# Two banks for the n gate's sums, the n input ahead of the score spread, and one copy for both lanes' chain counts

**Trace summary.** One profiled execution on the slowest core, in us unless ns is written; L12 is line 12 of the kernel. 1 busy time (PEld: TensorE's weight loads), 2 busy tenths in 40 slices (PEclk: granted clock), 3 DMA queues, 4 the chain that ended last, 5 costly groups with the idle time before them and its releaser, 6 DMA issues. The chain is left out here.

```text
span 298.9 us, 8081 instructions; the slowest of 8 cores (283.2 to 298.9 us)
## 1 busy us (share of the span) xinstructions
PE 275.0 (92%) x2095; PEld 255.9 (86%) x2095; DVE 217.4 (73%) x1055; ACT 210.6 (70%) x798; POOL 92.0 (31%) x211
## 2 busy tenths in 40 slices
PE   5799999999999999999999968998999989969774
PEld 4599998999898999999999957898999988968653
DVE  2489999999898998898999853455555557661852
ACT  1579897998899999999988753654646544527631
POOL 4245434447464644353443210000000003022630
PEclk9689999999999999999999995999999999979968
DMA  5987001211100000000000000000000000000002
GB/s 131 220 220 180 3 1 37 50 27 43 27 4 0 3 4 0 4 0 4 0 3 1 2 1 1 2 0 6 19 2 22 0 14 10 0 3 3 0 18 60
DMA packets 18911, 8.45 MB, mean 28 GB/s; under 512 B 4373, under 2 KB 18856, under 8 KB 18856
## 3 DMA queue, kind: packets, MB, share of 16 engines
q1 hardware_dynamic: 17892, 7.35, 10.2%
q10 hardware_dynamic: 964, 0.46, 0.6%
HBM read 6.37 MB, written 1.05 MB: 25 GB/s over the span
## 5 line engine op out<-in xcount | busy, mean ns | idle before, releaser
L1114 PE MATMUL bank<-xa_s,w_t 128*128 128x128 f32 x384 | 68.9, 287 | 0.7 <-DVE pre_s L855 0.3
L1114 PEld LDWEIGHTS bank<-xa_s,w_t 128*128 128x128 f32 x384 | 57.7, 200 | 2.3 <-DVE pre_s L855 0.8
L491 POOL TENSOR_TENSOR zw_s<-z_s,w_s 128x128 f32<-128x128 f32 x64 | 29.2, 456 | 67.4 <-ACT z_s L588 67.2
L1114 PE MATMUL bank<-w_s,w_t 128*128 128x128 f32 x258 | 43.9, 293 | 0.0
L1114 PEld LDWEIGHTS bank<-w_s,w_t 128*128 128x128 f32 x258 | 33.8, 191 | 1.5 <-DVE w_s L869 0.2
L602 ACT ACTIVATE h_a<-x_res,rs_a 128x128 f32<-128x128 f32 x64 | 30.8, 482 | 5.2 <-DVE rs_a L822 5.2
L700 ACT ACTIVATE r<-bank 128x128 f32<-128x128 f32 x40 | 11.1, 278 | 31.2 <-PE bank L1114 31.2
L849 DVE SCALAR_TENSOR_TENSOR hn_s<-bank,bcol,r_s 128x128 f32<-128x128 f32 x64 | 22.3, 349 | 11.1 <-ACT r_s L579 6.5
L1114 PE MATMUL bank<-m_s,w_t 128*128 128x128 f32 x126 | 27.3, 299 | 0.1
L457 POOL TENSOR_TENSOR rs_a<-rs_a,mhalf 128x2 f32<-128x2 f32 x32 | 25.6, 799 | 2.5
L1157 PE MATMUL bank<-pick,h_a 128*128 128x128 f32 x128 | 25.2, 280 | 0.0
(11 more groups left out here) (193 smaller groups left out, 760.7 us busy)
## 6 DMA issues: line engine op xcount, KB each, us to landing
x_res<-in_x_dram SPq DMA_DIRECT2D x15, 256.0 KB, 6.8
adj_s<-in_adj_dram SPq DMA_DIRECT2D x4, 128.0 KB, 7.2
adjn_scr<-low_s SPq DMA_DIRECT2D x1, 512.0 KB, 4.1
out_dram<-o_s SPq DMA_DIRECT2D x4, 128.0 KB, 2.1
h_own<-h_rows SPq DMA_DIRECT2D x24, 16.0 KB, 1.8
x_res<-in_x_dram SPq DMA_DIRECT2D x2, 128.0 KB, 3.5
w<-in_L_gnn_W_dram SPq DMA_DIRECT2D x2, 128.0 KB, 2.2
w_nat<-in_L_gnn_W_ih_dram ACTq DMA_DIRECT2D x1, 192.0 KB, 4.9
```

The costliest lines, as they stand in the source:

```text
L491: g_.tensor_tensor(zw_s[:, :], z_s[:, :], w_s[:, t % 2, :], ALU.mult).then_inc(zo_done, 1)
L1114: return mm(out_, l, r, start=start, stop=True, skip_group_check=True)
```

**Old kernel.**

- time, median of 3 runs: 300.64 us (299.71 to 300.79)
- profiled execution: 300.87 us
- span of its slowest core (core 3): 298.9 us
- busy share: PE, PEld, DVE, ACT, POOL: 92%, 86%, 73%, 70%, 31%
- spans of the eight cores: 283.2 to 298.9 us

**Task.**

```python
h = jnp.maximum(_layernorm(x), 0.0)
def step(W, inp):
    x, A = inp
    score = x @ pool_p / p_norm
    vals, idx = jax.lax.top_k(score, k)          # k = 128: all rows, in order of score
    x_hat = x[idx] * jnp.tanh(vals)[:, None]
    W_new = gru_cell(W[-1], x_hat)[None]
    out = A @ (x @ W_new[-1])
    return (W_new, out)
def gru_cell(h, xin):
    gi, gh = xin @ W_ih.T + b_ih, h @ W_hh.T + b_hh
    i_r, i_z, i_n = jnp.split(gi, 3, axis=-1)
    h_r, h_z, h_n = jnp.split(gh, 3, axis=-1)
    r, z = sigmoid(i_r + h_r), sigmoid(i_z + h_z)
    n = tanh(i_n + r * h_n)
    return (1.0 - z) * n + z * h
```

**Change tried.** The n gate's sums alternate between two banks by the step's parity; the first layer's output product moves from its own bank to a free quarter of bank bW. On TensorE the n input goes from behind the z input to right behind the r input, ahead of the score spread and the picked rows; it waits for the pre_s of the step before instead of this step's. The signal that an xa_s buffer is used comes from the z input. On VectorE gate_n2 goes directly behind gate_n, and mean_rstd_a and mean_rstd_b behind both. The chain products of both lanes signal once, and ScalarE copies both lanes, 256 columns, in one instruction, whose accumulated count is that of both lanes together.

```diff
-        bR, bZ, bN, bPrep, bSB, bXA, bW, bO = banks
+        bR, bZ, bN0, bPrep, bSB, bXA, bW, bN1 = banks
+        bN = (bN0, bN1)
...
             def chain_copies(t):
-                for lane in range(2):
-                    m, hop = chain_hop(t, lane)
-                    if m is None:
-                        continue
-                    for other in both_lanes:
-                        act.wait_ge(s_pow_ps[other], HOPS * m + hop + 1)
-                    src = bPrep[:, lane * P:(lane + 1) * P]
-                    if hop == 0:
-                        a.activation(flag_t[:, lane, :], src, ACT.Copy).then_inc(s_pow[lane], 1)
-                    elif hop < FIRST_SWEEPS - 1:
-                        a.activation(power[:, lane, hop % 2, :], src, ACT.Copy).then_inc(s_pow[lane], 1)
-                    else:
-                        a.activation(power[:, lane, hop % 2, :], src, ACT.Copy, accum_out=found[:, lane, hop - FIRST_SWEEPS + 1, m:m + 1]).then_inc(s_pow[lane], 1)
+                m, hop = chain_hop(t)
+                if m is None:
+                    return
+                act.wait_ge(s_pow_ps, HOPS * m + hop + 1)
+                src = bPrep[:, 0:LANES * P]
+                if hop == 0:
+                    a.activation(flat(flag_t), src, ACT.Copy).then_inc(s_pow, 1)
+                elif hop < FIRST_SWEEPS - 1:
+                    a.activation(flat(power[:, hop % 2, :, :]), src, ACT.Copy).then_inc(s_pow, 1)
+                else:
+                    a.activation(flat(power[:, hop % 2, :, :]), src, ACT.Copy,
+                                 accum_out=found[:, hop - FIRST_SWEEPS + 1, m:m + 1]).then_inc(s_pow, 1)
...
             def gate_n(t):
-                v.scalar_tensor_tensor(out=hn_s[:, :], in0=bN[:, P:2 * P], scalar=bcol[:, 5:6], in1=r_s[:, :],
+                v.scalar_tensor_tensor(out=hn_s[:, :], in0=bN[t % 2][:, P:2 * P], scalar=bcol[:, 5:6], in1=r_s[:, :],
...
             def x1(t, g):
-                v.tensor_tensor(x_of(g), x_of(g), bO[:, 0:P], ALU.add).then_inc(x1_done, 1)
+                v.tensor_tensor(x_of(g), x_of(g), bW[:, 3 * P:4 * P], ALU.add).then_inc(x1_done, 1)
...
-            pipeline(ROUNDS, [(GRU, chain(gate_n)), (2, chain(second(mean_rstd_a))), (GRU + 6, own(mean_rstd_b)), (GRU, chain(gate_n2)), (6, chain(rank)), (0, chain(stats_a)),
+            pipeline(ROUNDS, [(GRU, chain(gate_n)), (GRU, chain(gate_n2)), (2, chain(second(mean_rstd_a))), (GRU + 6, own(mean_rstd_b)), (6, chain(rank)), (0, chain(stats_a)),
...
             def gru_in_z(t):
                 need(pe, z_done, t)
-                add(bZ[:, 0:P], w_t[:, W_IH + 1, :], xa_s[:, t % XN, 0, :], True)
+                add(bZ[:, 0:P], w_t[:, W_IH + 1, :], xa_s[:, t % XN, 0, :], True).then_inc(xa_used, 1)
 
             def gru_in_n(t):
+                need(pe, pre_done, t - 1)
                 if t == 0:
                     pe.wait_ge(s_setp, 3)
-                need(pe, pre_done, t)
-                add(bN[:, 0:P], w_t[:, W_IH + 2, :], xa_s[:, t % XN, 0, :], True).then_inc(n_gi, 1)
+                add(bN[t % 2][:, 0:P], w_t[:, W_IH + 2, :], xa_s[:, t % XN, 0, :], True)
...
             def turn_h(t, g):
                 pe.wait_ge(wn_sb, min(g + 2, G))
+                pe.wait_ge(x1_done, min(g + 2, G))
...
-            pipeline(ROUNDS, [(GRU, chain(gru_state)), (GRU, chain(gru_state_w)), (GRU - 1, chain(gru_in_r)), (6, chain(spread)),
-                             (7, chain(pick_rows)), (1, prep_chains), (GRU - 1, chain(gru_in_z)), (GRU - 1, chain(gru_in_n)),
+            pipeline(ROUNDS, [(GRU, chain(gru_state)), (GRU, chain(gru_state_w)), (GRU - 1, chain(gru_in_r)), (GRU - 1, chain(gru_in_n)), (6, chain(spread)),
+                             (7, chain(pick_rows)), (1, prep_chains), (GRU - 1, chain(gru_in_z)),
```

More of the change, by code:

```diff
@@ L120, in graph_layers @@
         power = sb("power", [P, 2, 2, P], BF16)
-        found = sb("found", [P, LANES, len(MORE_SWEEPS), NBK])
+        found = sb("found", [P, len(MORE_SWEEPS), NBK])
         more_f = sb("more_f", [1, len(MORE_SWEEPS), NBK])
@@ L177, in graph_layers @@
         s_flag = sem("flags_ready")
-        s_pow_ps, s_pow = [sem(f"power_product{i}") for i in range(2)], [sem(f"power_copied{i}") for i in range(2)]
+        s_pow_ps, s_pow = sem("power_products"), sem("powers_copied")
         s_cnt_ps, s_more, s_last = sem("chains_counted"), sem("more_ready"), sem("last_rows_ready")
@@ L189, in graph_layers @@
         r_done, z_done, n_done = sem("r_ready"), sem("z_ready"), sem("n_ready")
-        n_gi = sem("n_gate_input_sum")
+        xa_used = sem("gate_inputs_of_xa")
         hn_done, pre_done, zo_done = sem("hn_scaled"), sem("n_input_ready"), sem("zw_ready")
@@ L257, in graph_layers, with chain_hop @@
         CLEAR = 4
-        def chain_hop(t, lane):
+        def chain_hop(t):
             m, hop = divmod(t - CHAIN_AT, HOPS)
@@ L562, in copy_weights1 @@
                 act.wait_ge(s_wt_ps, 3)
-                a.activation(bcol[:, 0:6], bO[:, 0:6], ACT.Copy).then_inc(s_wt_sb, 1)
+                a.activation(bcol[:, 0:6], bN1[:, 0:6], ACT.Copy).then_inc(s_wt_sb, 1)
                 act.wait_ge(s_wt_sb, 2)
@@ L614, in copy_xa @@
                 act.wait_ge(xa_ps, t + 1)
-                need(act, n_gi, t - XN + 1)
+                need(act, xa_used, t - XN + 1)
                 need(act, out_ps, own_last(t - XN + 1))
@@ L789, in biases @@
                     dve.wait_ge(s_setp, 2)
-                    v.tensor_scalar(z_bias[:, :], bN[:, P:P + T], bias[:, 1:2], None, ALU.add).then_inc(s_setp, 1)
+                    v.tensor_scalar(z_bias[:, :], bN0[:, P:P + T], bias[:, 1:2], None, ALU.add).then_inc(s_setp, 1)
             def biases1(t):
@@ L801, in r_biases @@
                     dve.wait_ge(s_spread, 3)
-                    v.tensor_copy(br_bc[:, :], bN[:, 0:P]).then_inc(s_rb, 1)
+                    v.tensor_copy(br_bc[:, :], bN0[:, 0:P]).then_inc(s_rb, 1)
             dve.wait_ge(s_const, 10)
@@ L854, in gate_n2 @@
                 need(dve, n_done, t)
-                v.scalar_tensor_tensor(out=pre_s[:, :], in0=bN[:, 0:P], scalar=bcol[:, 2:3], in1=hn_s[:, :],
+                v.scalar_tensor_tensor(out=pre_s[:, :], in0=bN[t % 2][:, 0:P], scalar=bcol[:, 2:3], in1=hn_s[:, :],
                                        op0=ALU.add, op1=ALU.add).then_inc(pre_done, 1)
@@ L928, in link_flags @@
             def link_flags(t):
-                for lane in range(2):
-                    m, hop = chain_hop(t, lane)
-                    if hop == 0:
+                m, hop = chain_hop(t)
+                if hop == 0:
+                    for lane in both_lanes:
                         dve.wait_ge(s_masked, LANES * m + lane + 1)
-                        need(dve, s_pow_ps[lane], HOPS * m)
+                        need(dve, s_pow_ps, HOPS * m)
                         v.tensor_scalar(link_flag[:, lane, :], link(lane, m, m), 0.0, None, ALU.not_equal).then_inc(s_flag, 1)
@@ L1107, in _ @@
             pe.wait_ge(s_brload, 32)
-            mm(bN[:, 0:P], ones_rows[:, :], br_rows[:, :], start=True, stop=True).then_inc(s_spread, 1)
+            mm(bN0[:, 0:P], ones_rows[:, :], br_rows[:, :], start=True, stop=True).then_inc(s_spread, 1)
             pe.wait_ge(s_hload, 16)
-            mm(bN[:, P:P + T], ones_rows[0:1, :], hold_row[:, :], start=True, stop=True).then_inc(s_spread, 1)
+            mm(bN0[:, P:P + T], ones_rows[0:1, :], hold_row[:, :], start=True, stop=True).then_inc(s_spread, 1)
             keep_busy(4)
@@ L1128, in turn_weights1 @@
                 pe.wait_ge(s_bload[0], 16 * 2)
-                turn(bO[:, 0:6], b_nat[0:6, :], ident[0:6, 0:6]).then_inc(s_wt_ps, 1)
+                turn(bN1[:, 0:6], b_nat[0:6, :], ident[0:6, 0:6]).then_inc(s_wt_ps, 1)
             def turn_weights2(t):
@@ L1198, in gru_state_w @@
                 pe.wait_ge(w_ready, t + 1)
-                add(bN[:, P:2 * P], w_t[:, W_HH + 2, :], w_s[:, t % 2, :]).then_inc(n_ps, 1)
+                add(bN[t % 2][:, P:2 * P], w_t[:, W_HH + 2, :], w_s[:, t % 2, :]).then_inc(n_ps, 1)
                 add(bZ[:, 0:P], w_t[:, W_HH + 1, :], w_s[:, t % 2, :]).then_inc(z_ps, 1)
@@ L1210, in layer0 @@
                 need(pe, x1_done, g)
-                mm(bO[:, 0:P], xa_s[:, t % XN, 1, :], wn_s[:, g % 2, :], start=True, stop=True).then_inc(out_ps, 1)
+                mm(bW[:, 3 * P:4 * P], xa_s[:, t % XN, 1, :], wn_s[:, g % 2, :], start=True, stop=True).then_inc(out_ps, 1)
             def turn_h(t, g):
@@ L1238, in prep_chains @@
             def prep_chains(t):
[L1240 to L1246, removed]
+                m, hop = chain_hop(t)
+                if m is None:
+                    return
+                need(pe, s_pow, HOPS * m + hop)
+                if hop == 0:
+                    pe.wait_ge(s_flag, LANES * (m + 1))
+                    pe.wait_ge(s_wt_sb, 10)
+                for lane in both_lanes:
+                    cols = bPrep[:, lane * P:(lane + 1) * P]
                     if hop == 0:
```

(9 more changed lines are left out.)

**Effect.** New time over old: 1.0288, so slower.

| | before | after |
|---|---|---|
| time, median | 300.17 us (299.45 to 300.79) | 309.66 us (307.05 to 312.49) |
| ratio | | 1.0288, 95% interval 1.0212 to 1.0364 |
| span of core 3, granted clock | 298.9 us, 0.960 | 305.6 us, 0.986 |
| last r gate minus second r gate, core 3 | 156.77 us | 164.35 us |

The changed kernel is slower, by 8.6 us (1.0288 times 300.17 less 300.17).

A forecast was written before the change was run, and what follows sets the result against it. The prediction took the first layer's recurrent loop (r gate to m_s product to next r gate) as the bound: 5.8 plus 1.3 less 1.8 us gave 5.3 us, nearly 306 us, shaded to 305.4 us, range 300.2 to 308.5.

The forecast's parts named there:

- The n input ahead of the score spread: TensorE: a 0.22 us product delays spread, rank and m_s; 32 light steps lose 0.18 us each, 32 others 0.04 us.
- mean_rstd_a behind gate_n2: VectorE: its new place given no cost, named only as possibly shortening the way from hn_s to pre_s.
- The gains: Removed waits of the n input on pre_s, at most 0.8 us; one ScalarE copy replacing two, 1 us allowed.
- The sum: Whole run: 5.8 plus 1.3 less 1.8 us gained, 5.3 us slower, nearly 306 us, shaded to 305.4 us.
- The route to "not slower": Rank's slack or shorter hn_s to pre_s, with ScalarE copies: 299 us; faster by over 0.5% 0.14, within 0.5% 0.13.
- the prediction's strongest way to no loss: VectorE: rank has enough slack against the spread after all, of which 0.09 us is visible.
- The other way: VectorE: mean_rstd_a's new place behind gate_n2 shortens hn_s to pre_s; no separate size or chance given.

**Why the prediction had the sign right and the size too small.**

**The main cause of the measured 8.6 us (300.2 to 308.8 us, ratio 1.0288) is that VectorE begins rank (the instruction that reads the score spread) later in most steps, and m_s, which closes the recurrent loop, stands behind rank in VectorE's order.** The median distance from pre_s to rank went from 0.27 us to 0.49 us, and to 0.62 us in the steps that hold mean_rstd_a. From the second to the last r gate the recurrence grew from 156.8 to 164.4 us, 7.6 us. Two of the change's moves do it, the n input on TensorE and mean_rstd_a (with mean_rstd_b) on VectorE. With both undone the kernel took 300.36 us against 300.46 us before.

**The n input ahead of the score spread (mechanism right, sum near, its parts less so).** The prediction said that one more product of 0.22 us ahead of the spread makes rank and m_s 0.18 us late in the 32 light steps (those without extra products) and adds 0.04 us in the others, 7.1 us in all. The lightest steps went from 2.37 to 2.59 us, the whole 0.22. The 0.18 came from a step taken as light that holds mean_rstd_a (the one around 109.2 us in the trace of before), where rank began 0.09 us after the spread's end; in 36 of the 64 steps before, rank began 0.04 us after it. Fewer steps than 32 were hit in full: between the kernels with neither move and with this one, 21 of the 62 intervals grew by 0.15 us or more (4.5 us together), the others by 2.0 us together. That the sum came near is in part luck, as the errors go opposite ways. With this move alone, the rest of the change except mean_rstd_a's place being in, the recurrence took 162.0 us, against 155.5 us with neither move: 6.5 us. Moving the n input by one place, directly behind the spread, took the recurrence back to 156.3 us and the kernel to 300.84 us. That shows that all but 0.9 us of it is the spread's wait and not the early n input as such.

**mean_rstd_a behind gate_n2 (the step that failed).** The sum had no cost for it; the prediction named its new place only as something that might shorten the way from hn_s to pre_s. It does that by some 0.04 us, but pre_s was no longer what m_s waited for. In its new place the instruction falls on GpSimd's zw_s product: its median went from 0.16 to 0.43 us, and in all 24 steps where it began during that product and not just at its end, it ended within 0.03 us of it. mean_rstd_b, which runs for the eight own graphs, was held in the same way in six of them. rank waits behind it. With these two alone put back, the recurrence fell from 164.4 to 162.0 us, 2.4 us; with the n input already put back, undoing it was worth 4.7 us (160.2 to 155.5 us). The two costs overlap, since both delay the same instruction: alone 6.5 and 4.7 us, together 8.9. With zw_s only cleared by GpSimd, the product left out, mean_rstd_a took 0.15 us in the same place and the recurrence 161.5 us. The trace of before held the warning: the one mean_rstd_a that began early in such a product (at 47.70 us) took 0.41 us. The Trainium skill ("SBUF — State Buffer", section "Who interferes with whom") has a VectorE instruction with two SBUF inputs contend with a GpSimd instruction that reads SBUF. These durations agree with it; whether the reading or the length of the product matters, no run separates, as the clear is also shorter (0.20 against 0.46 us).

**The gains (near in size).** Predicted were at most 0.8 us from the wait on pre_s and 1 us from the single copy of both lanes. The two banks and the copy together, with both moves undone, gave 1.3 us in the recurrence. In the whole time it can't be seen.

**The sum.** 7.1 less 1.8 plus the missing 2.4 us is 7.7 us, and the recurrence measured 7.6. The prediction then shaded its 5.3 us down to 4.8, for which nothing in the runs speaks. By measured terms it is 6.5 plus 2.4 less 1.3, 7.6 us.

About 1 us of the measured 8.6 lies outside the recurrence. The time is that of the slowest core, and that core is not always the same one: core 3 in 14 of the 26 executions of before whose cores are on record, core 6 in all four of the changed kernel. On core 3 nothing is left over: its median span went from 297.9 to 305.5 us, 7.6 us. On core 6 it went from 296.9 to 307.7 us, 10.9 us. In the two profiled executions, what core 6 does behind the last r gate took 118.5 us at a mean granted clock of 0.98 before and 125.7 us at 0.92 after. On core 3 that part went the other way, 122.6 us at 0.93 before and 119.3 us at 0.97 after. The change doesn't touch the three layers that run there, and why the granted clock in them differs stays open. Nor can the whole times of the other kernels show more, as their intervals are 5 us wide. With mean_rstd_a and mean_rstd_b alone put back the time was 7.7 us longer than before (ratio 1.0257) while the recurrence and core 3's median span were each 5.2 us longer. With the n input alone put back the time was 7.0 us longer (ratio 1.0234), the recurrence 3.4 us and core 3's median span 2.2 us; two of its four executions, 303.07 and 304.45 us, lie 2.6 and 4.0 us above the 300.46 us of before. The range ended at 308.5 us, below the measured 309.66.

**The route to "not slower".** The prediction's strongest way to no loss was that rank has slack against the spread. In light steps it has none to speak of: a step of 2.36 us had the spread done 0.04 us before rank began, no step had it closer, and the lightest steps lost the whole 0.22 us. The other way, a shorter stretch from hn_s to pre_s, is real but is those 0.04 us.

**What to carry to other kernels.**

Before an instruction is moved ahead in one engine's order, look at what it passes: the one passed may feed an in-order engine on which the instruction that closes the loop stands behind the consumer. Read the loop on every engine it crosses, and count what merely stands in its way (rank, mean_rstd_a) as part of it. A tiny VectorE instruction is not free wherever there is a gap: with two SBUF inputs beside a GpSimd product it took 0.43 us instead of 0.16, so look at what GpSimd runs at the new place.

**What the runs showed of the hardware.**

A VectorE instruction on 128 x 2 elements with two SBUF inputs had a median of 432 ns beside a GpSimd product of 0.46 us, and 152 ns (149 to 164) in the same place when GpSimd only cleared the tile in 0.20 us. Begun 0.03 to 0.25 us behind the product's start, it ended 0.01 to 0.03 us after the product did. Begun within 0.01 us of the product's start, it was not held: with the n input alone put back, one begun at 129.35 us took 0.15 us, and the product 0.48 instead of 0.46. rank, with one input in PSUM and one in SBUF, began during such a product too (in the changed kernel at 103.87, with zw_s from 103.58 to 104.04) and kept its 0.35 us. The trace of before shows the cost only once at this size (0.41 us at 47.70), since in its old place the instruction met the product only twice.
